# Masking later keys with sixteen more stacked rows, and GpSimd selects, in two attention steps

## What was changed

For steps 0 and 4 of layer 1, the stacks get 16 more rows. In the keys, row i is 1 for keys of the i-th sixteenth (64 keys); in the queries, row i is -32768 where the query lies in an earlier sixteenth. The score matmul then runs over 121 rows instead of 105 and adds -32768 to every score of a later sixteenth. The extra matmul is gone, and the triangle of the diagonal block is masked by GpSimd's select, as in the other steps. Four more transfers on SyncE's queue fill the rows, and the first score matmul of layer 1 waits for them.

```diff
+GATES = 16
+FAR = -32768.0
-def masks_after(l, s):
-    return l == 0 or s % G > 0
-def mask_turn(l, s):
-    return sum(masks_after(*divmod(n, STEPS)) for n in range(STEPS * l + s))
+def gated_step(l, s):
+    return l == 1 and s % G == 0
...
+            def load_gates():
+                at = slice(ROWS + ALIBI + 3, ROWS + ALIBI + 3 + GATES)
+                sp.dma_start(ks[at, 0:2, :, :].rearrange("p r j n -> p (r j) n").bitcast(U16),
+                             krows[ALIBI + 3:ALIBI + 3 + GATES, :].unsqueeze(1).to_broadcast([GATES, 8, N])).then_inc(gates_in, 16)
+                for half in range(2):
+                    cols = slice(CH * half, CH * half + CH)
+                    sp.dma_start(first_queries(at, half).bitcast(U16),
+                                 krows[ALIBI + 3 + GATES:, cols].unsqueeze(1).to_broadcast([GATES, 4, CH])).then_inc(gates_in, 16)
+                sp.dma_start(qs[at, 1, :, :].bitcast(U16),
+                             krows[ALIBI + 3 + GATES:, :].unsqueeze(1).to_broadcast([GATES, 4, N])).then_inc(gates_in, 16)
...
                     load_half(l, 1)
+                    load_gates()
                     load_stack(l, 1)
                     send_parts(l, 2)
                     send_half(l, 0)
...  mask_exponentials
-                        if masks_after(l, s):
-                            block = exponentials(s, q, lo, lo + P)
-                            pool.wait_ge(p_ready, PIECES * S + 4 * q + 4)
-                            pool.affine_select(block, block, ...).then_inc(masked, 1)
+                        block = exponentials(s, q, lo, lo + P)
+                        pool.wait_ge(p_ready, PIECES * S + 4 * q + 4)
+                        pool.affine_select(block, block, ...).then_inc(masked, 1)
...  key_major
                 if s == 0 and q == 0 and j == 0:
                     pe.wait_ge(first_in, 16 * 3 * (l + 1))
+                    if l:
+                        pe.wait_ge(gates_in, 64)
...
-                rows = ROWS + l * ALIBI + 3
+                rows = ROWS + l * ALIBI + 3 + gated_step(l, s) * GATES
-                diagonal = lo == P * kt and not masks_after(l, s)
                 last = pe.matmul(bank[...], key_stack(l, s)(j)[0:rows, P * kt:P * kt + P],
-                                 query_columns(s, slice(0, rows), j, lo, hi), start=True, stop=not diagonal)
-                if diagonal:
-                    last = pe.matmul(bank[...][:, lo - CH * part:lo - CH * part + P], identb, mask_k, start=False, stop=True)
+                                 query_columns(s, slice(0, rows), j, lo, hi), start=True, stop=True)
...  values
-                if lo == P * kt and masks_after(l, s):
-                    pe.wait_ge(masked, QT * mask_turn(l, s) + kt + 1)
+                if lo == P * kt:
+                    pe.wait_ge(masked, QT * step_no(l, s) + kt + 1)
...  shape_constants
+    group = np.arange(N) // (N // GATES)
+    keys = (group == np.arange(GATES)[:, None]).astype(np.float32)
+    queries_behind = np.where(np.arange(GATES)[:, None] > group, np.float32(FAR), np.float32(0))
+    krows = np.concatenate([np.stack([high] * 3 + [low] * 3 + [one] * 3), parts_of(keys)[0], parts_of(queries_behind)[0]])
```

More of the change, by code:

```diff
@@ L392, in program @@
         keys_in = [sem("keys_in0"), sem("keys_in1")]
+        gates_in = sem("gates_in")
         half_in, first_in, turned_half, half_taken = [sem("half_in0"), sem("half_in1")], sem("first_in"), sem("turned_half"), sem("half_taken")
@@ L505, in _ @@
             for b in range(NB):
-                sp.dma_start(ks[ROWS:ROWS + 3, b, 0, :].bitcast(U16), krows[ALIBI:, :]).then_inc(keys_in[b], 16)
+                sp.dma_start(ks[ROWS:ROWS + 3, b, 0, :].bitcast(U16), krows[ALIBI:ALIBI + 3, :]).then_inc(keys_in[b], 16)
             sp.dma_start(ebb[:, :], ebias.partition_broadcast(P)).then_inc(router_in, 16)
@@ L543, in load_key_rows @@
                 sp.dma_start(ks[ROWS:ROWS + ALIBI + 3, :, :, :].rearrange("p r j n -> p (r j) n").bitcast(U16),
-                             krows.unsqueeze(1).to_broadcast([ALIBI + 3, 4 * SBANKS, N])).then_inc(keys_in[0], 16)
+                             krows[0:ALIBI + 3, :].unsqueeze(1).to_broadcast([ALIBI + 3, 4 * SBANKS, N])).then_inc(keys_in[0], 16)
             def load_keys(b):
@@ L731, in mask_exponentials @@
                     if lo == P * kt:
-                        if masks_after(l, s):
-                            block = exponentials(s, q, lo, lo + P)
-                            pool.wait_ge(p_ready, PIECES * S + 4 * q + 4)
-                            pool.affine_select(block, block, [[0, 4], [1, P]], ALU.is_ge, 0.0, base=0, channel_multiplier=-1).then_inc(masked, 1)
+                        block = exponentials(s, q, lo, lo + P)
+                        pool.wait_ge(p_ready, PIECES * S + 4 * q + 4)
+                        pool.affine_select(block, block, [[0, 4], [1, P]], ALU.is_ge, 0.0, base=0, channel_multiplier=-1).then_inc(masked, 1)
                         if s == 0 and kt == HALF - 1:
@@ L1005, in key_major @@
                 wait(pe, p_ready, n - len(KM_BANKS) + 1)
-                rows = ROWS + l * ALIBI + 3
+                rows = ROWS + l * ALIBI + 3 + gated_step(l, s) * GATES
                 kt, part = quads(s)[q]
                 lo, hi = queries(s, q)
-                diagonal = lo == P * kt and not masks_after(l, s)
                 last = pe.matmul(bank[KM_BANKS[n % len(KM_BANKS)]][:, lo - CH * part:hi - CH * part], key_stack(l, s)(j)[0:rows, P * kt:P * kt + P],
-                                 query_columns(s, slice(0, rows), j, lo, hi), start=True, stop=not diagonal)
-                if diagonal:
-                    last = pe.matmul(bank[KM_BANKS[n % len(KM_BANKS)]][:, lo - CH * part:lo - CH * part + P], identb, mask_k, start=False, stop=True)
+                                 query_columns(s, slice(0, rows), j, lo, hi), start=True, stop=True)
                 last.then_inc(st_ready, 1)
@@ L2035, in shape_constants @@
     one = parts_of(np.ones(N, np.float32))[0]
-    krows = np.stack([high] * 3 + [low] * 3 + [one] * 3)
+    group = np.arange(N) // (N // GATES)
+    keys = (group == np.arange(GATES)[:, None]).astype(np.float32)
+    queries_behind = np.where(np.arange(GATES)[:, None] > group, np.float32(FAR), np.float32(0))
+    krows = np.concatenate([np.stack([high] * 3 + [low] * 3 + [one] * 3), parts_of(keys)[0], parts_of(queries_behind)[0]])
     counts = np.concatenate([np.arange(NEXP), P * np.arange(TT), np.arange(2 * SPAIRS), np.arange(P)]).astype(np.float32)
```

## The program it belongs to

```python
x = x + attn_a(layernorm(x))          # causal, one key/value head for all 16 query heads
x = x + ffn(layernorm(x))
x = x + attn_b(layernorm(x))
x = x + ffn(layernorm(x))

# attn_b
slopes = 0.5 ** (exponents * 8.0 / n_heads)       # exponents 1..16
bias = slopes[:, None, None] * rel[None]          # rel = key position - query position
bias = where(pos_key <= pos_query, bias, -inf)
scores = einsum('bhqd,bhkd->bhqk', q, k) / sqrt(16) + bias
out = einsum('bhqk,bhkd->bhqd', softmax(scores), v) @ Wo.T
```

## Baseline

| | before |
|---|---|
| time, median of 3 (lowest to highest) | 1097.03 us (1093.98 to 1099.86) |
| the profiled execution: its own time, its span | 1101.69 us, 1099.9 us |
| PE (TensorE) busy | 1014.1 us, 92% |
| DVE (VectorE) busy | 760.7 us, 69% |
| ACT (ScalarE) busy | 584.7 us, 53% |
| POOL (GpSimd) busy | 403.1 us, 37% |
| chain that ended last, by engine | PE 68%, DVE 17%, ACT 5%, issue 4% |

### One profiled run, no edit

The page is one execution under the profiler, slowest core; times in us unless marked ns, Lnnn a source line. Parts: engine busy times, 40 slices in busy tenths (PEclk is TensorE's granted clock), DMA queues, the critical chain, the costliest instruction groups (busy, mean ns, idle before and its releaser), DMA issues.

```text
span 1099.9 us, 19837 instructions
## 1 busy us (share of the span) xinstructions
PE 1014.1 (92%) x6850; PEld 644.9 (59%) x6850; DVE 760.7 (69%) x1564; ACT 584.7 (53%) x1262; POOL 403.1 (37%) x426
## 2 busy tenths in 40 slices
PE   4899999999999898999889999999999998899987
PEld 3433333333368678988776333344334876799876
DVE  6788888888266864438669888887863667644465
ACT  4445667777653244533355657776677442455332
POOL 3411633322537036444643012322235261462650
PEclk9879999999999999999999999999999999999989
DMA  3611111110116124632258333332210441355441
GB/s 128 185 37 50 41 27 38 41 41 13 41 40 215 44 85 149 162 116 83 62 153 204 62 66 72 63 65 50 49 28 23 127 147 44 96 160 140 129 129 49
DMA packets 66579, 94.97 MB, mean 86 GB/s; under 512 B 19621, under 2 KB 50773, under 8 KB 64423
## 3 DMA queue, kind: packets, MB, share of 16 engines
q1 hardware_dynamic: 46469, 52.28, 17.5%
q10 hardware_dynamic: 13100, 22.53, 8.2%
q0 software_dynamic: 6912, 18.88, 6.6%
HBM read 66.33 MB, written 26.67 MB: 85 GB/s over the span
## 4 chain that ended last, share of the span: by engine, by line
PE 68%; DVE 17%; ACT 5%; issue 4%; POOL 2%; DMA 2%; another core or an unknown queue 1%; ACTq 1%; SPq 0%; DVEq 0%; POOLq 0%
PE o_ps L1028 13%; PE st_ps L1010 11%; PE su_ps L971 7%; PE st_ps L237 6%; PE st_ps L239 6%; PE st_ps L238 6%; DVE mab L1645 4%; PE st_ps L971 3%; PE su_ps L1168 3%; PE o_ps L1168 3%; ACT pt L1373 2%; DVE hf L1858 2%; PE su_ps L975 2%; ACT hh L1399 1%; DVE hl L1862 1%
## 5 line engine op out<-in xcount | busy, mean ns | idle before, releaser
L1373 ACT ACTIVATE pt<-st_ps 128x512 f32<-128x512 f32 (+3 forms) x768 | 328.9, 494 | 176.7 <-PE st_ps L1010 117.8
L1010 PE MATMUL st_ps<-qs,ks 99*128 99x512 bf16 (+7 forms) x768 | 245.2, 332 | 9.3 <-ACT pt L1373 6.8
L1645 DVE TENSOR_REDUCE mab<-su_ps 128x1 f32<-128x512 f32 (+3 forms) x302 | 190.2, 660 | 23.8 <-PE su_ps L975 17.1
L735 POOL TENSOR_SCALAR_AFFINE_SELECT pt<-pt 128x512 f32<-128x512 f32 x112 | 71.2, 636 | 342.5 <-ACT pt L1373 342.5
L1028 PE MATMUL o_ps<-pt,vp 128*32 128x512 f32 (+3 forms) x1536 | 164.6, 503 | 1.9 <-POOL pt L735 1.0
L971 PE MATMUL su_ps<-ks,qs 102*128 102x512 bf16 (+7 forms) x538 | 161.5, 329 | 4.2 <-DVE mc L1645 2.7
L1010 PEld LDWEIGHTS st_ps<-qs,ks 99*128 99x128 bf16 (+1 forms) x768 | 73.7, 98 | 115.6 <-ACT pt L1373 64.5
L816 POOL DMA_INDIRECT rows_in<-rows,source x80 | 78.1, 976 | 126.5 <-DVE source L1903 61.3
L1399 ACT CAST hh<-hf 128x512 fp32r<-128x512 f32 x64 | 39.7, 620 | 154.7 <-DVE hf L1858 150.8
L1645 DVE TENSOR_REDUCE mab<-st_ps 128x1 f32<-128x512 f32 (+2 forms) x152 | 100.3, 660 | 13.9 <-PE st_ps L975 10.4
L237 PE MATMUL st_ps<-xt_h,wu 128*128 128x512 f32 x256 | 101.7, 397 | 7.1 <-DVE xt_l L1537 4.5
(11 more groups left out here) (230 smaller groups left out, 2029.8 us busy)
## 6 DMA issues: line engine op xcount, KB each, us to landing
wu_raw<-w_units_dram SPq DMA_DIRECT2D x32, 384.0 KB
outs<-rows_out ACTq DMA_DIRECT2D x40, 256.0 KB
q_parts<-hml SPq DMA_DIRECT2D x16, 384.0 KB, 3.2
wexp_raw<-w_units_dram SPq DMA_DIRECT2D x16, 384.0 KB, 6.5
inv<-inverses SPq DMA_DIRECT2D x128, 32.0 KB, 1.8
rows<-xn SPq DMA_DIRECT2D x8, 512.0 KB, 6.0
qs<-q_parts ACTq DMA_DIRECT2D x10, 384.0 KB
k_parts<-hml SPq DMA_DIRECT2D x8, 384.0 KB, 2.6
```

The lines of the kernel that those rows point to most:

```text
L735: pool.affine_select(block, block, [[0, 4], [1, P]], ALU.is_ge, 0.0, base=0, channel_multiplier=-1).then_inc(masked, 1)
L1010: last = pe.matmul(bank[KM_BANKS[n % len(KM_BANKS)]][:, lo - CH * part:hi - CH * part], key_stack(l, s)(j)[0:rows, P * kt:P * kt + P], que ...
L1373: act.activation(exponentials(s, q, lo, hi)[:, j, :], bank[KM_BANKS[i % len(KM_BANKS)]][:, lo - CH * part:hi - CH * part], ACT.Exp, scale= ...
L1645: dve.tensor_reduce(to, bank[SU_BANKS[n % len(SU_BANKS)]][:, 0:share * width].rearrange("p (j k) -> p j k", j=share), AX.X, ALU.max).then_ ...
```

## Timing with the edit

About level: a run takes 0.46% more time than it did.

| | before | after |
|---|---|---|
| time, median (lowest to highest), 26 runs each | 1097.4 us (1093.8 to 1106.0) | 1103.0 us (1097.1 to 1108.2) |
| ratio to before, 95% interval | | 1.0046 (1.0029 to 1.0062) |
| the profiled execution: its own time, its span | 1101.69 us, 1099.9 us | 1099.15 us, 1097.4 us |
| PE busy | 1014.1 us | 1007.0 us |
| POOL busy | 403.1 us | 411.7 us |

A forecast was written before the change was run, and what follows sets the result against it. TensorE was taken to set the pace, or nearly, in the second attention; 3.5 us of removed matmuls less 1 (selects), 0.5 (transfers) and 0.5 (VectorE) left 1.5 us gained, so 1095.5 us, range 1090 to 1100 us.

The forecast's parts named there:

- The step that failed: Four mask-row transfers before the second attention's first score matmul: 0.5 MB, about 2 us at 270 GB/s, mostly hidden, taken as 0.5 us.
- most of it hidden: Claim that most of the transfers' about 2 us would not show, since the first score matmul comes at 603 us.
- The way to the other side: Transfers delay query and key parts, first step starts 2 us later, selects wait: 1100.5 us; slower by over 0.5%: 0.09.
- 5 us of selects: In the slower case, the second attention's new selects wait behind GpSimd's divisions, adding 5 us.
- A share of 0.94: DMA engines already 0.94 busy at 270 GB/s in the stretch the four new transfers are ahead of.
- The removed matmuls: Second attention: 64 small mask matmuls gone, each about 0.055 us of TensorE's stream, 3.5 us gained in sum.
- 1 us for the selects: 16 more GpSimd selects: about 0.4 us by rate, possibly longer holds in the first step; 1 us taken for all selects.
- 0.5 us for VectorE: In the second attention's first step some of the gain runs into VectorE's maxima, a loss of 0.5 us.
- Selects and rows: Second attention: 1 us for all selects; nothing for 16 more rows, which lengthen a matmul's contraction, not its columns.

## Afterwards

### Why the prediction was wrong

The forecast was 1095.5 us, a little faster, in a range of 1090 to 1100 us; measured were 1103.0 us, slower by 5.0 us (3.2 to 6.8). Below, the opening is the time from the load of the key rows to the first score matmul of the second attention, and the steps are the time from that matmul to the start of the last one.

- **The main cause.** The four transfers that fill the mask rows, 0.53 MB, stand in the stretch of the second attention's opening in which the DMA engines are full. Added alone to the kernel before, with its masks unchanged, they made it 5.6 us slower (3.3 to 7.8), as much as the whole change. Issued early instead, behind the load of the key rows, they left the changed kernel at 0.9991 of the time before (0.9968 to 1.0015). Where the change has them, they hold back the parts of queries on their way to memory. ScalarE waits 5.4 us instead of 1.1 us until the buffer of those parts is free, VectorE stops behind ScalarE and TensorE behind VectorE, and the first score matmul comes 54.9 us after the load of the key rows instead of 50.0 us.
- **The step that failed: "0.5 MB is about 2 us at that rate, most of it hidden, ... I take 0.5 us."** The step priced four transfers by a rate and took most of that as hidden. The opening grew by 4.9 and 5.5 us in two profiles of the changed kernel and by 5.3 us with the transfers alone. Both halves were wrong. The rate was read off the moment of 590 to 600 us, 270 GB/s; in the 8 us behind the issue of the new transfers (580 to 588 us) the changed kernel moved 123 and 160 GB/s with a DMA share over 1, and the kernel before had moved no more than 194 and 143 GB/s there (rows below). By those rates of before, 0.53 MB is about 3.1 us, an estimate that was open to the prediction. The profile's table of queues gives a like figure for the packets: SyncE's queue held the 16 engines 17.9% of 1097.4 us against 17.5% of 1099.9 us, about 4 us more (3.0 us by the profile with the transfers alone, 4.4 us by the second one of the changed kernel). It is rough: the rounding is a us, and ScalarE's queue went from 8.2% to 8.4% with the same bytes. And "most of it hidden, since the first score matmul comes at 603 us" looked for the wrong waiter. Nothing waited for the mask rows; what waited was a buffer whose transfer stood behind them. A part of the 4.9 us came on top by the clock: behind the gap of 3.5 us TensorE's next ten matmuls of 256 columns started 0.21 us apart instead of 0.12 us, 1.0 us in all, and they stand in the chain of waits.

The rows of 580 to 588 us, of before and then of after (the last three numbers are granted clock, DMA share, GB/s):

```profile
580.00:584.00 4.00, 4.00 (x23) 2.65 (x22) 3.37 (x6) 2.28 (x5) 2.32 (x2) 1.00 1.21 194
584.00:588.00 4.00, 4.00 (x33) 3.39 (x33) 3.54 (x6) 2.01 (x8) 1.90 (x2) 1.00 1.01 143
```

```profile
580.00:584.00 4.00, 4.00 (x29) 3.01 (x27) 3.45 (x7) 2.08 (x4) 2.40 (x3) 1.00 1.13 123
584.00:588.00 4.00, 4.00 (x27) 2.97 (x27) 3.46 (x9) 2.06 (x9) 1.28 (x2) 1.00 1.11 160
```

- **The way to the other side was named and priced too low.** The prediction had "the four transfers hold back the loads and the parts of queries and keys behind them", with 2 us, and came to 1100.5 us only with 5 us of selects that did not occur. A share of 0.94 was read as a warning; it should have been read as no room at all.
- **The removed matmuls: right in kind and size within the steps, not shown in the whole time.** Forecast were 3.5 us less 1 us for the selects and 0.5 us for VectorE, 2.0 us net. The steps take 249.3 us in the kernel with nothing but the transfers added and 246.5 us in both profiles of the changed kernel: 2.8 us shorter with the 16 selects in. (In the kernel before they took 250.2 us, but with a granted clock of 0.61 for 4 us of the first step, so it is not the one to compare with.) The two stretches that hold the fifth step, in the rows below, give 30.49 + 30.79 us before and 29.74 + 29.74 us after, 1.8 us. Not all of it is the matmuls': in the first of them one issue of a transfer by ScalarE's queue took 1.62 us instead of 0.44 us and held up the exponentials (row below). The same happened in the kernel with the transfers alone (1.54 us) and in the one with selects and no transfers (1.27 us), which needed 30.47 us for such a stretch without any mask matmul, 0.73 us more than 29.74 us. So the change itself gave about 2.8 - 0.7 = 2.1 us. It may be less: the kernel with the transfers alone had a second slow issue, of 1.04 us, in its first step, and what that cost can't be parted off.
- **Selects and rows.** The 64 selects of the second attention made TensorE wait 2.4 us (1.7 and 0.7 us), the 48 of before 1.5 us. The score matmuls took no longer over 121 rows: in the changed kernel those of 512 columns took 380 ns over 121 rows and 381 ns over 105, those of 384 columns 328 and 330 ns, those of 256 columns 276 ns both (means of the second attention).
- **What stays open.** The opening and the steps sum up to 4.9 - 2.1 = 2.8 us, or 5.5 - 2.1 = 3.4 us by the second profile, at the lower end of the measured 3.2 to 6.8 us. The kernel with early transfers and the one without any fall short in the same way: 2.1 us should be gained, the ratios show 1.0 and 0.1 us, with intervals that reach to 3.5 and 2.3 us faster; and the changed kernel's ratio, 1.0046, is hardly under the 1.0051 of the transfers alone. Whether the kernels with selects in place of matmuls lose a us or two elsewhere can't be settled here, since over eight profiles the time before the second attention varies from 549 to 563 us, and the time behind its last score matmul from 242.5 to 248.9 us. Why the slow issue came in the three kernels whose score matmuls all run over 105 rows and in none of the others is open too.

In these timeline rows of before, SyncE sends the maxima of the fifth, sixth and seventh step of the second attention, and ScalarE's queue issues the slow transfer; from one send to the next is one step's time:

```profile
728.18 1.82 SPq L582 DMA_DIRECT2D qs<-nmx  x3
...
745.49 1.62 ACTq L1351 DMA_DIRECT2D ks<-k_parts  x1
...
758.67 1.82 SPq L582 DMA_DIRECT2D qs<-nmx  x3
789.46 1.83 SPq L582 DMA_DIRECT2D qs<-nmx  x3
```

The same sends, and the issue at that place, in after:

```profile
729.39 1.83 SPq L592 DMA_DIRECT2D qs<-nmx  x3
...
746.13 0.44 ACTq L1360 DMA_DIRECT2D ks<-k_parts  x1
...
759.13 1.83 SPq L592 DMA_DIRECT2D qs<-nmx  x3
788.87 1.84 SPq L592 DMA_DIRECT2D qs<-nmx  x3
```

### What to carry to other kernels

Where the profile shows the DMA engines at a share near 1, a new transfer can cost its full engine time although nothing waits for its data: ask which buffer release or load stands behind it, and follow that one to TensorE. Price it by what the queue moves in the very stretch it falls into, or by its packets, and move constants to where no transfer with a waiter stands behind them (here 27 us earlier; they filled the engines there too, a share of 1.01 from 553 to 557 us, and the opening stayed at 50.0 us). Another issuing queue did not help here.

### What the runs showed of the hardware

- ScalarE's and SyncE's queues compete for the same engines: with the transfers on ScalarE's queue the opening was 54.3 us, on SyncE's 54.9 us, without them 50.0 us. The Trainium skill says so in "DMA: Bandwidth & Descriptors", section "Issuing engines are not separate DMA queues": transfers "will ultimately run on the same 16 DMA engines and interleave with each other". The traces here agree.
- Behind the added transfers, issuing itself slowed down: SyncE's slowest issue of a transfer of key parts in the opening took 3.25 and 3.82 us in two profiles of the changed kernel and 9.14 us with twice the bytes, against 0.36 us in the kernel before and with the transfers issued early.
- A gap in TensorE's work was followed by a lower clock: 3.5 us of idling before 599.4 us, then a granted clock of 0.64 from 600 to 604 us. With twice the bytes the engine did nothing from 600 to 604 us, and the clock stood at 0.50, the level of 1.2 GHz, until 608 us. In the changed kernel the matmuls of 256 columns behind the gap started 0.21 us apart, at the full clock 0.12 us, so about 1 us of the 4.9 us is the clock's. These runs do not show how much idle time it takes: in the kernel before TensorE was busy only 2.32 of 4 us from 568 us and the granted clock stayed at 1.00, but after 2.86 of 4 us from 638 us it was 0.61 for 4 us.
- Sixteen more rows of contraction cost no time that a row shows. The Trainium skill states for the weight load ("TensorE: Matmul & The Clock Gate", section "LDWEIGHTS (loading the stationary operand)") that its columns count and not its rows; here the loads of the changed kernel's score matmuls took a mean of 98 ns over 121 rows and 97 ns over 105, in agreement. The matmuls themselves took 380 and 381 ns for 512 columns.
